# A pause of GpSimd ahead of each gather of tile 1

### Which function is being tuned?

```python
e = jnp.stack([tbl_f[ids[:, f]] for f in range(24)], axis=1)   # (1024, 24, 16)
Xk = X0 = e
for W in (W0, W1, W2):                                         # 64 outputs each
    Xk = jnp.einsum('bfd,bhd,fho->bod', X0, Xk, W.reshape(24, Xk.shape[1], 64))
    outs.append(Xk.sum(axis=2))
h = jnp.concatenate([jnp.concatenate(outs, axis=1), dense_ctx], axis=1)   # 208 columns
h = jnp.maximum(h @ W_top1 + b_top1, 0.0)
h = jnp.maximum(h @ W_top2 + b_top2, 0.0)
y = h @ W_top3
```

### What does the change do?

The write of `pause_sb` and the wait for it stand ahead of every gather of tiles 1 to 7, where they stood ahead of those of tiles 2 to 7; the count that is waited for starts one tile earlier.

```diff
                 for f in range(F):
-                    if t >= 2:
-                        pool.memset(pause_sb[:, :], 0.0).then_inc(paused, 1)
-                        pool.wait_ge(paused, F * (t - 2) + f + 1)
+                    pool.memset(pause_sb[:, :], 0.0).then_inc(paused, 1)
+                    pool.wait_ge(paused, F * (t - 1) + f + 1)
 
                     after(pool, z_ready, PER_SLOT * (2 * t - 5) + 2 * PER_SLOT * f // F)
                     gather(t, f, gathered[t % 2])
```

### What does the profiler show before the change?

One profiled execution on the slowest core, in us unless ns is written; L12 is line 12 of the kernel. 1 busy time (PEld: TensorE's weight loads), 2 busy tenths in 40 slices (PEclk: granted clock), 3 DMA queues, 4 the chain that ended last, 5 costly groups with the idle time before them and its releaser, 6 DMA issues.

```text
span 412.0 us, 6926 instructions
## 1 busy us (share of the span) xinstructions
PE 361.4 (88%) x2624; PEld 159.4 (39%) x2624; DVE 302.0 (73%) x299; ACT 185.1 (45%) x347; POOL 231.6 (56%) x324
## 2 busy tenths in 40 slices
PE   0532485999999999999999998999969999999997
PEld 0200373422323333444444434444323454343465
DVE  3210252699698989998998898989598989898800
ACT  1000020024362536566564736584547575745374
POOL 5777205888888888888878888888850000000000
PEclk9999999899999999999999999999999999999999
DMA  7521038979998798999899979998999699950000
GB/s 214 153 48 9 2 89 174 225 126 230 231 213 226 175 240 154 229 248 255 160 233 245 247 153 234 236 237 147 223 249 258 128 229 247 264 136 30 0 4 2
DMA packets 56884, 71.07 MB, mean 173 GB/s; under 512 B 31153, under 2 KB 36017, under 8 KB 56850
## 3 DMA queue, kind: packets, MB, share of 16 engines
q1 hardware_dynamic: 49138, 69.04, 72.7%
q0 software_dynamic: 5632, 1.45, 3.5%
q10 hardware_dynamic: 2080, 0.13, 0.4%
HBM read 50.15 MB, written 1.58 MB: 126 GB/s over the span
## 4 chain that ended last, share of the span: by engine, by line
PE 75%; DMA 8%; issue 7%; DVE 5%; ACT 3%; another core or an unknown queue 1%; SPq 1%; DVEq 0%; ACTq 0%
PE ps_x L406 46%; PE ps_b L406 11%; PE ps_tower L406 8%; PE ps_turn L406 6%; DMA B_sb<-x_sb 4%; DVE Z L383 3%; PE ps_turn L459 2%; DMA x_scratch<-x_rows 1%; PE ps_turn L467 1%; DMA small_ids_sb<-small_ids 1%; DVE Z L346 1%; DMA C<-x_scratch 1%; DVE Z L373 1%; PE ps_tower L412 1%
## 5 line engine op out<-in xcount | busy, mean ns | idle before, releaser
L383 DVE TENSOR_TENSOR Z<-A,ps_b 128x1024 f32<-128x1024 f32 x192 | 221.7, 1218 | 12.3 <-PE ps_x L406 7.4
L215 POOL DMA_INDIRECT x_rows<-tbl,ids_sb x176 | 180.7, 1026 | 52.8 <-POOL pause_sb L227 26.4
L406 PE MATMUL ps_x<-Z,w_sb 128*64 128x512 f32 x768 | 184.5, 598 | 0.7 <-DVE Z L383 0.5
L373 DVE TENSOR_TENSOR Z<-A,C 128x1024 f32<-128x1024 f32 x48 | 57.8, 1224 | 33.7 <-issue 10.9
L406 PEld LDWEIGHTS ps_x<-Z,w_sb 128*64 128x64 f32 x768 | 49.0, 136 | 80.5 <-issue 58.6
L227 POOL MEMSET pause_sb<- 128x288 f32 x144 | 50.7, 352 | 20.9 <-DMA x_scratch<-x_rows 20.7
L691 ACT ACTIVATE x_diag<-ps_turn,mask_sb 128x192 f32<-128x192 f32 x128 | 50.6, 604 | 13.4 <-PE ps_turn L467 12.8
L406 PE MATMUL ps_x<-Z,w0s_sb 128*64 128x512 f32 x192 | 45.6, 598 | 7.3 <-DVE Z L373 7.1
L406 PE MATMUL ps_b<-Z,small_sb 128*16 128x128 f32 x288 | 22.2, 339 | 33.2 <-issue 22.7
L704 ACT COPY G<-ps_turn 128x416 f32<-128x416 f32 x31 | 15.7, 505 | 56.7 <-PE ps_turn L406 43.6
L674 ACT COPY ps_b<-B_sb 128x1024 f32<-128x1024 f32 x36 | 36.9, 1025 | 7.0 <-DMA B_sb<-x_sb 7.0
(11 more groups left out here) (60 smaller groups left out, 191.0 us busy)
## 6 DMA issues: line engine op xcount, KB each, us to landing
A<-x_scratch SPq DMA_DIRECT2D x48, 512.0 KB
B_sb<-x_sb SPq DMA_DIRECT2D x72, 256.0 KB
C<-x_scratch SPq DMA_DIRECT2D x32, 512.0 KB
x_rows<-tbl,ids_sb POOLq DMA_INDIRECT x176
x_quarters<-x_scratch SPq DMA_DIRECT2D x16, 96.0 KB
x_scratch<-x_rows SPq DMA_DIRECT2D x7, 192.0 KB
small_ids_sb<-small_ids SPq DMA_DIRECT2D x2, 512.0 KB, 5.3
w_sb<-w SPq DMA_DIRECT2D x2, 384.0 KB
```

The lines of the kernel that those rows point to most:

```text
L215: pool.indirect_dma_start(out=x0_rows[t % 2][:, f * D:(f + 1) * D], out_offset=None, in_=tables[f], in_offset=bass.IndirectOffsetOnAxis(ap ...
L373: nc.vector.tensor_tensor(Z[s % ZR][:, :], A[u % AS][i][:, :], C[u % 2][i][:, :], ALU.mult).then_inc(z_ready, 1)
L383: nc.vector.tensor_tensor(Z[s % ZR][:, :], A[u % AS][i][:, :], ps_b[j % 2][:, :], ALU.mult)\
L406: return nc.tensor.matmul(out, lhsT, rhs, start=start, stop=stop)
```

### How long did it take before?

| | before |
|---|---|
| median of 3 runs | 413.43 us |
| profiled execution, its own time | 413.9 us |
| its span in the trace | 412.0 us |
| PE busy | 361.4 us (88%) |
| VectorE busy | 302.0 us (73%) |
| ScalarE busy | 185.1 us (45%) |
| GpSimd busy | 231.6 us (56%) |
| mean granted TensorE clock | 0.996 |

### What happened to the run time?

Faster: a run takes 2.8% less time than it did.

Ten runs of each kernel: a median of 399.71 us (396.77 to 402.25) with the change, 412.0 us (407.54 to 415.36) before. The ratio is 0.9719, with a 95% interval of 0.9674 to 0.9764. The profiled execution took 395.64 us, the fastest of the changed kernel that was timed, and its span is 393.7 us; so the difference of 18.3 us between the two traces is larger than that of the medians, 12.3 us. Some executions, whatever the kernel, come out a few per cent longer as a whole: medians and ranges here are of all executions, ratios and their intervals of the others alone.

A forecast was written before the change was run, and what follows sets the result against it. The start-up was taken as held by TensorE lacking instructions beside unbroken gathers; a gain of 15 us (7 to 21), all on the path, with the 8.4 us of pauses still leaving tile 2 earlier, gave 398 us, range 388 to 409.

The forecast's parts named there:

- TensorE is short of instructions while gathers follow each other: Start-up, tile 0's one-hot matmuls beside tile 1's gathers: idle put down to issue; paused gathers would allow 16.6 instructions a microsecond.
- The stage ends 7 to 21 us earlier: Start-up one-hot matmuls: 480 instructions left from about 14.6 us would end near 30 to 44 us instead of 50.7.
- the rate taken as the free one: One-hot matmuls once gathers are over: 38 in 2.34 us, at which the remaining ones take 15 us, ending near 30.
- All of it is on the path: The 7 to 21 us gain counts fully: tile 0's copy and store follow directly, then a chain with TensorE nearly full.
- The price of 24 pauses, 8.4 us, tile 1 gathered by 52 us: GpSimd: 24 pauses of 352 ns end tile 1's gathers near 52 us, not 44; tile 2 still starts some 12 earlier.
- The strongest way to the other side: Start-up: a 352 ns pause frees too little, the stall lasts 8.4 us longer, kernel about 421 us; slower given 0.06.

### Why was the prediction right, and which step was mis-sized?

The main cause is shown: the kernel got faster because TensorE no longer stalls beside tile 1's gathers. The matmuls that rebuild tile 0's rows sat 22.7 us in idle time that no data explained, 1.7 us with the pauses, and the copy of the last of those rows moved from 58.22 to 29.20 us. With the gathers held back until after those matmuls, and no pause at all, the copy started at 25.90 us, so the gathers are the cause. The stall then fell on what TensorE does next: single transposes that wait for no data came 1 to 2 us apart, its signal that unit 0's first layer was done came at 76.52 us, no earlier than before the change (76.14), and the kernel was back within about 1% of its old time (ratio 0.9881, 0.9767 to 0.9996). With pauses of 8 columns instead of 288 the copy started at 42.91 us and the kernel took 407.24 us: the length of the pause counts.

- **TensorE is short of instructions while gathers follow each other** (predicted from idle time put down to issue, and from 16.6 instructions a microsecond beside paused gathers later on): borne out as to where and when. That it is the fetching of instructions is argued, not shown. ScalarE and VectorE stood as well in some runs, but until a step of a count that TensorE raises: with 8 columns both began at 40.6 us, just after its last step at 40.52, though the matmuls are recorded as through by 32 us. What TensorE shares with GpSimd there stays open, as does why the stall outlasted the unpaused gathers by 21 us when these came later.
- **The stage ends 7 to 21 us earlier**: mis-sized, too low. Its end, read from the copy behind it, came 29 us earlier in the first trace, 23 in a second. The prediction let the one-hot matmuls end at 50.7 us before the change, but that is the end of the first of two sets of tables; the chain of the kernel before has the last of them from 52.87 to 56.09 us (start us, us, what):

```profile
52.87 3.22 PE ps_b L406 x112
```

  In the changed kernel the last ones end at 26.82 us. The same row, 112 matmuls in 3.22 us, shows that the rate taken as the free one, 38 in 2.34 us, was too low as well. The pauses took hold at once, from 13.33 us on, the stage was then limited by VectorE, which formed ten one-hot tiles without a break from 17.05 to 25.54 us, and the copying and the first layer behind it ran shorter too: unit 0 was 32.4 us ahead.
- **All of it is on the path**: this step failed. 12.3 us of the 32.4 reached the end in the medians, 18.3 in the two traces. Tile 2's gathers follow tile 1's on GpSimd. The prediction saw that they would start 12 us earlier (11.5 measured) and took that for slack; it should have set it against a start 30 us earlier. Their store came 15.7 us earlier, so unit 4 lost 10.3 us of the lead waiting for their rows, and TensorE ran from 110 to 120 us at a granted clock of 0.51 of full speed, the lower of its two levels, after it had gone short of work. With 12 of tile 2's 24 gathers left out the changed kernel took 383.64 us, 16 us less; the same cut in the kernel before gained nothing (413.62 us). So the wait is shown, and it exists only with the early start; not all of the 16 us need be unit 4's, since the cut brings the later tiles forward too. In three traces with the early start, one of them with pauses twice as wide, the span ended 298.0 or 298.1 us after tile 2's store, wherever that came (95.69, 98.12 and 102.68 us).
- **The price of 24 pauses, 8.4 us, tile 1 gathered by 52 us**: about right; the last gather of tile 1 ends at 53.2 us and tile 2's first starts at 53.82. With pauses twice as wide tile 2's store came 7.0 us later in the trace, and the kernel took 401.25 us, which the runs don't separate from 399.71.
- **The strongest way to the other side, a pause too short to help and the stall lasting 8.4 us longer, 421 us**: didn't happen at 288 columns.

The two mis-sized terms pulled against each other: a start 32 us early in place of 15, and 20 us of it given back (10.3 of them at unit 4 and 3.7 after it in the trace; the other 6.0 are what the traces differ by more than the medians). So it is in part luck that 398 us came so near to 399.71: the sum was nearer than its reasons.

The stretch of the new wait in the changed kernel (from:to, length, busy us and instructions of PE, PEld, DVE, ACT, POOL, then PEclk, DMA share, GB/s):

```profile
90.00:100.00 10.00, 10.00 (x72) 4.05 (x70) 9.47 (x9) 2.05 (x4) 8.22 (x13) 1.00 0.35 36
100.00:110.00 10.00, 7.36 (x34) 2.05 (x30) 3.48 (x3) 0.00 (x0) 8.37 (x14) 0.98 1.03 274
110.00:120.00 10.00, 5.38 (x12) 0.92 (x12) 5.19 (x5) 5.67 (x11) 8.37 (x12) 0.51 1.05 252
```

Until 100 us the DMA engines are at 0.35 because unit 4's operands may not be loaded before tile 2 is stored; then they are full, PE runs dry, and its clock falls behind it.

### What carries over to other kernels?

Idle time ahead of plain matmuls that the profile puts down to issue, beside indirect DMAs that follow each other at once, is worth a trial pause between them: 24 pauses of 0.35 us moved the end of a stage from 56 to 27 us and brought 12 us in all. When a stage is moved up, ask of every stream that feeds the later ones whether it moves up by as much; here the gathers moved by 11.5 us where the compute moved by 32. And where an engine seems to stand with its inputs ready, look when the count that it waits for rose, and not only when the instructions ahead are recorded as done. Leaving out half of a suspected producer's work, in the kernel before as well as in the changed one, told a new wait from mere relief: 16 us in one and nothing in the other.

### What did the runs show of the hardware that had not been expected?

In the stall TensorE's signals can come long after its recorded matmuls. With 8-column pauses ScalarE stood 14.41 us and VectorE 9.74 us until the last step of TensorE's count at 40.52 us, some 9 us after the last matmul that is recorded ahead of it; with the gathers held back that distance was 26 us (50.5 and 76.52 us). With 288 columns the two are 0.6 us apart (26.22 and 26.81 us). Which of the two is late, the matmul or its signal, isn't shown.

The instructions of TensorE that did come during the stall of the kernel before came on a raster: idle times of 0.3, 1.0, 1.7 and 2.4 us around matmuls of 0.37 us, steps of 0.7 us. In the trace of the kernel before, one 16 KB transfer of instructions fell between 36 and 38 us and the next between 54 and 56 us, and the stall ended at 48.36 us, at neither of them. The Trainium skill, in "Runtime: NRT & Kernel Launch", section "Instruction fetch mechanics", says that instructions are refilled in blocks of 16 KiB and that the fetch is hidden because instructions are issued more slowly than the memory is filled. The size agrees with the trace (21 packets, 0.34 MB). Whether the fetch stayed hidden here no run shows: the 22.7 us of idle time ahead of those matmuls would speak against it only if the fetch is what they waited for.

GpSimd's record of a gather isn't the gather: tile 0's last one ended at 13.3 us in the changed kernel, and the store that waits for its rows was issued at 15.20 us. The Trainium skill, in "Perfetto Trace Analysis", section "DMA Instruction — SWDGE (GPSIMD)", says that the record ends when the descriptors have been written and not when the data has moved; the 1.9 us agree.

Some of GpSimd's own writes were drawn out: the pause of 288 columns took 0.35 us as a rule, but two of the six that were written while VectorE formed the one-hot tiles took 0.79 and 0.87 us. What set those two apart stays open.
